# A gated mLSTM attention with a mixture of experts: TensorE's turn-back products placed behind both of the next tile's decays

### What is the reference?

```python
log_D = log_fg + jnp.transpose(ig, (0, 1, 3, 2))          # decays, lower triangle
max_log_D = jnp.max(log_D, axis=-1, keepdims=True)
D = jnp.exp(log_D - max_log_D)
qk = jnp.einsum('bhsd,bhtd->bhst', qh, kh) / jnp.sqrt(dh)
C = qk * D
normalizer = jnp.maximum(jnp.abs(C.sum(-1, keepdims=True)), jnp.exp(-max_log_D))
Cn = C / (normalizer + EPS)
h = jnp.einsum('bhst,bhtd->bhsd', Cn, vh)
mu, var = h.mean(-1), ((h - mu) ** 2).mean(-1)
hn = (h - mu) * rsqrt(var + EPS) * ln_scale
x = x + tanh(g_xattn) * hn
x = x + tanh(g_ffn) * mixture_of_experts(layernorm(x))
```

### What was edited?

`back` of tile r-1 moves behind decay 1 of tile r+1 in TensorE's order, and ScalarE's `square` of tile r-1 moves behind the exponential of that decay. No instruction is added or removed.

```diff
@@ tensor, step @@
                 if not is_last:
                     ring_free(use(next2(r)))
                     decay(i, r + 1, 0, bank(r, next2(r)))
-                if r >= 1:
-                    back(i, r - 1, use(OUT))
                 if not is_last:
                     ring_free(use(next2(r) + 1))
                     decay(i, r + 1, 1, bank(r, next2(r) + 1))
+                if r >= 1:
+                    back(i, r - 1, use(OUT))
@@ scalar, step @@
                 if not is_last:
                     exps(r + 1, 0, use(next2(r)), bank(r, next2(r)))
+                if not is_last:
+                    exps(r + 1, 1, use(next2(r) + 1), bank(r, next2(r) + 1))
                 if r >= 1:
                     square(i, r - 1)
-                if not is_last:
-                    exps(r + 1, 1, use(next2(r) + 1), bank(r, next2(r) + 1))
```

### What does the profiler show before the change?

The page is one execution under the profiler, slowest core; times in us unless marked ns, Lnnn a source line. Parts: engine busy times, 40 slices in busy tenths (PEclk is TensorE's granted clock), DMA queues, the critical chain, the costliest instruction groups (busy, mean ns, idle before and its releaser), DMA issues.

```text
span 788.6 us, 20116 instructions
## 1 busy us (share of the span) xinstructions
PE 685.6 (87%) x7407; PEld 597.4 (76%) x7408; DVE 506.3 (64%) x992; ACT 409.3 (52%) x848; POOL 391.4 (50%) x594
## 2 busy tenths in 40 slices
PE   0785069999999886789999999999999999999994
PEld 0553057777777765678889998999999999999993
DVE  4762846777777787966338787533557666676750
ACT  0766246676666665544454232223556666666662
POOL 2111347888878875632111534132246675757654
PEclk9999579999999999999999999999999999999998
DMA  7982363544545721286761313243678787988854
GB/s 247 297 293 69 138 208 110 182 136 152 157 140 181 236 83 54 84 306 240 265 206 54 108 54 107 55 98 105 190 225 225 233 234 244 232 258 219 254 142 57
DMA packets 90726, 135.66 MB, mean 172 GB/s; under 512 B 16720, under 2 KB 44112, under 8 KB 90672
## 3 DMA queue, kind: packets, MB, share of 16 engines
q1 hardware_dynamic: 74128, 107.41, 41.7%
q0 software_dynamic: 7168, 17.04, 11.0%
q10 hardware_dynamic: 9376, 10.49, 4.2%
HBM read 92.32 MB, written 34.21 MB: 160 GB/s over the span
## 4 chain that ended last, share of the span: by engine, by line
PE 65%; DVE 7%; ACT 5%; DMA 4%; issue 2%; POOL 2%; SPq 0%; POOLq 0%; ACTq 0%; DVEq 0%
PE psH L1229 30%; PE psY L1249 15%; PE psO L702 4%; PE psQ L660 4%; PE ring L645 3%; PE ring L670 2%; ACT dec L744 2%; PE ring L676 2%; PE psT L1209 2%; DMA xT<-over13l 1%; DMA out<-ystage,sidx 1%; ACT state L757 1%; DMA amr<-am 1%; PE psR L1276 1%; DVE xl L1478 1%
## 5 line engine op out<-in xcount | busy, mean ns | idle before, releaser
L1229 PE MATMUL psH<-xh,w13h 128*128 128x256 f32 (+1 forms) x768 | 220.5, 287 | 2.8 <-issue 2.8
L1229 PE MATMUL psH<-xh,w13l 128*128 128x256 f32 (+1 forms) x768 | 215.2, 280 | 0.0
L1229 PE MATMUL psH<-xl,w13h 128*128 128x256 f32 (+1 forms) x768 | 214.9, 280 | 0.0
L1721 POOL TENSOR_TENSOR hl<-sg,hh 128x256 fp32r<-128x256 f32 (+1 forms) x96 | 79.4, 833 | 178.2 <-ACT hh L1352 177.7
L1229 PEld LDWEIGHTS psH<-xh,w13h 128*128 128x128 f32 (+1 forms) x768 | 137.8, 179 | 10.9 <-issue 10.0
L1229 PEld LDWEIGHTS psH<-xl,w13h 128*128 128x128 f32 (+1 forms) x768 | 138.0, 180 | 0.8
L1229 PEld LDWEIGHTS psH<-xh,w13l 128*128 128x128 f32 (+1 forms) x768 | 137.8, 179 | 0.0
L1347 ACT ACTIVATE sg<-psH 128x256 f32<-128x256 f32 (+1 forms) x96 | 36.4, 379 | 126.5 <-PE psH L1229 125.8
L1484 DVE TENSOR_TENSOR sg<-sg,psH 128x256 f32<-128x256 f32 (+1 forms) x96 | 39.9, 416 | 94.2 <-ACT sg L1347 94.2
L744 ACT ACTIVATE dec<-ring 128x512 f32<-128x512 f32 x128 | 74.0, 592 | 26.9 <-PE ring L648 26.2
L821 DVE SCALAR_TENSOR_TENSOR dec<-psQ,dec 128x512 f32<-128x512 f32 x128 | 79.3, 680 | 6.9 <-PE psQ L660 6.2
(11 more groups left out here) (224 smaller groups left out, 1397.5 us busy)
## 6 DMA issues: line engine op xcount, KB each, us to landing
raw<-w13T SPq DMA_DIRECT2D x64, 352.0 KB, 4.4
gcT<-ctxT ACTq DMA_DIRECT2D x8, 1024.0 KB, 5.8
kT<-ctxT SPq DMA_DIRECT2D x16, 512.0 KB, 5.6
ctxs<-ctx SPq DMA_DIRECT2D x16, 512.0 KB, 3.7
xn<-xnorm SPq DMA_DIRECT2D x16, 512.0 KB, 4.0
out<-xres SPq DMA_DIRECT2D x16, 512.0 KB, 4.8
raw<-w2T SPq DMA_DIRECT2D x16, 512.0 KB
qst<-qT_all SPq DMA_DIRECT2D x14, 512.0 KB, 6.4
```

Of the source, the lines that this page charges most:

```text
L1229: last = nc.tensor.matmul(psH[m][0:n, v, :], w[wp][:, c, col:col + n], x[xp][:, c, :], start=(c == 0 and k == 0), stop=(c == DC - 1 and k ...
L1721: nc.gpsimd.tensor_tensor(hs[u.p][1][0:n, m, :], sg[0:n, m, :], hs[u.p][0][0:n, m, :].bitcast(F32), ALU.subtract).then_inc(hl_ready, 1)
```

### How fast was the old version?

| | before |
|---|---|
| time, median of 3 runs | 794.55 us (789.97 to 797.62) |
| time of the profiled execution | 790.37 us |
| its span | 788.6 us |
| TensorE busy | 685.6 us (87%) |
| VectorE busy | 506.3 us (64%) |
| ScalarE busy | 409.3 us (52%) |
| GpSimd busy | 391.4 us (50%) |
| TensorE busy from 200 to 240 us, inside the attention | 36.34 us of 40 |
| granted clock from 200 to 240 us | 1.00 |

### What was expected?

TensorE was taken as nearly full in the attention. About 5 us from the later `gather_state` and about 1 us from `queries` behind `back` made about 6 us more; forecast 800.5 us, range 793 to 806.

### What happened to the run time?

Change in run time: +0.86%.

The kernel after took 800.79 us (median of 13 runs, 795.39 to 803.24), the one before 792.09 us (13 runs, 789.63 to 797.81) beside it. The ratio is 1.0086, with a 95% interval of 1.0062 to 1.0109: slower by 0.9%. (The two medians alone differ by 8.70 us, 1.1%, just above the interval; 0.86% of 792.09 is 6.8 us.)

A forecast was written before the change was run, and what follows sets the result against it.

The forecast's parts named there:

- both terms of the sum: Later `gather_state`, about 5 us, and `queries` directly behind `back`, about 1 us; together about 6 us more.
- The wait of `gather_state`: In odd steps it needs the `psO` that `take` has read: 0.33 us later, over 16 batches about 5 us.
- `queries` directly behind `back`: On TensorE, float32 behind float32 without a bf16 decay between: 0 to 0.15 us a tile, about 1 us in all.
- The idle 0.27 us behind `outT`: TensorE's idle time ahead of `back`; decay 1 cannot fill it, as it waits for the same `outT`.
- The earlier exponential: ScalarE's exponential of decay 1 comes earlier, but nothing waited for it; no size given.
- The way to the other side: TensorE changes between float32 and bf16 once less per tile; 0.2 us saved in 32 tiles, over 6 us, gives 793 us.

### Why was the prediction right in its time, and where it was wrong?

The measured outcome was 800.79 us, slower by 0.86% (0.62 to 1.09%); forecast were 800.5 us, with a range of 793 to 806. The direction was right, and the time lies in the range. But both terms of the sum were too small, one had the wrong cause, and that the time was met to 0.3 us was partly luck.

**The main cause.** In the loop two tiles take 12.96 us where they took 12.32, 0.64 us more. Two delays make it up. In the step without `gather_state` TensorE itself takes 0.21 us longer. In the step with it, `gather_state` starts 0.43 us later, because `back`, the square and `take` ahead of it are that much later; TensorE's own 0.21 us lie beneath this. With the change made and `take` shortened, so that TensorE no longer idles ahead of `gather_state`, two tiles still took 12.72 us: 0.40 us are TensorE's own, about 0.2 in each step, and 0.24 us are the wait on top.

TensorE's part comes from decay 1 going ahead of `back`: its small corner product, 32 rows, used to start in the same instant as the 32-row products of `queries`, and now stands alone between the 128-row groups of the decay and of `back`. From the first group behind `outT` to `queries` TensorE took 1.33 us before and 1.54 after. With that product alone moved between two 128-row groups in the kernel before, this stretch took the same 1.54 us, two tiles took 12.72 us, and the kernel ran at a ratio of 1.0045 (1.0016 to 1.0075). With the change made but the product put back beside `queries`, the stretch took 1.29 us, two tiles took 12.45 us and the ratio was 1.0001 (0.9970 to 1.0032). What goes with the cost is how often TensorE changes between 128-row and 32-row groups in that stretch. With one change up to the start of `queries` it took 1.33 and 1.29 us, with three it took 1.54 and 1.54.

The Trainium skill, TensorEngine Tiling (Array Packing), section Tiling Modes, Key Properties, says that changing the tiling mode, and not just the tile, drains TensorE, and that different tiles can load weights and multiply in parallel. The traces here agree with what a reader can see of it: two changes more go with 0.21 us more, and in the kernel before the corner product and `queries` start together. The drain itself is in no row.

**The wait of `gather_state`: right in its mechanism, 0.33 us forecast and 0.43 measured.** The prediction said that `back`, the square and `take` come 0.45 us later, that `gather_state` alone has no slack, and that it would start 0.33 us late, once in each of 16 batches, about 5 us. In the two pairs of tiles that follow each other in the loop it started 3.31 and 3.40 us behind the first group after `outT`, where in the same pairs before it was 2.88 and 2.97: 0.43 us late in both. The prediction took 0.12 us of the 0.15 between the end of `take`'s third instruction and `gather_state` as room. There was none: from the start of that instruction to `gather_state` it is 0.23 us in the one pair and 0.32 in the other, in the kernel before as in the one after. Over 16 batches 0.43 us are 6.9 us, not 5.

Not all of it is new idle time, as TensorE itself reaches that point 0.21 us later. The trace after shows 3.1 us of idle time, about 0.2 us a batch (the list of waits of the kernel after, 100 to 320 us; engine, tile, line, what ended the wait: total, times, longest; L690 is `gather_state` and L838 the third instruction of `take`):

```profile
PE psO L690 <- DVE sm L838: 3.1, 15, 0.2
```

With `take`'s first product halved, which ends `take` earlier, two tiles took 0.24 us less.

**`queries` directly behind `back`, 0 to 0.15 us a tile, about 1 us in all: wrong in cause and size.** It was put down to float32 behind float32. When the corner product stood between `back` and `queries`, that hand-over went only from 1.10 to 1.06 us. When it stood directly behind `back` in the kernel before, with bf16 work between `back` and `queries`, the full 0.21 us was lost all the same. TensorE's own part is 0.40 us for two tiles. The prediction let it show in one of the two steps only, about 1 us in all. What shows beside the 0.43 us of the other step is the full 0.21 us of the step without `gather_state`, 3.4 us over 16 batches.

**What was luck.** By the pitch of the loop the two terms, forecast as 5 and 1 us, are 6.9 and 3.4. The forecast time was still met, for two reasons that the prediction did not give. It added its 6 us to 794.55 us, the median of 3 runs, while the kernel before took 792.09 us in the 13 runs beside the kernel after. And the whole difference, 6.8 us by the ratio (4.9 to 8.6) and 8.7 us between the medians, is less than the 10 us that the loop's pitch, from one execution of each kernel, would give over 16 batches.

**What was right besides.** The idle 0.27 us behind `outT` was not filled: the first group behind it waits 0.28 us in the trace after. The earlier exponential helped nobody: with TensorE's order alone changed, and ScalarE's as before, the loop took the same 12.96 us. ScalarE's order alone, with TensorE's as before, made two tiles take 13.12 us and the ratio 1.0112 (1.0076 to 1.0149), as the square then waits for decay 1 and its exponential, and TensorE idles 0.75 us ahead of `gather_state`.

**The way to the other side did not open.** It was that one change less between float32 and bf16 would save 0.2 us a tile. The new order in fact has two such changes less in a tile, as the decays stand together and `back` and `queries` do, and nothing was saved: from `back` it took 1.10 us both to a float32 and to a bf16 group of 32 rows. The changes that matter here are those between row groupings, and the new order has two more.

**What closes the account.** With the corner product beside `queries` and `take` shortened, but decay 1 still ahead of `back`, two tiles took 12.31 us, and the ratio was 1.0013 (0.9990 to 1.0035). The 0.21 us divide, by the starts of neighbouring groups, into about 0.1 us for one more hand-over from 128 to 32 rows (`back` to the next group 1.10 us instead of 1.01, the decay to the next group 0.33 instead of 0.23) and 0.11 us from the corner product to the 128-row group behind it. That it is the row shape, and not another property of this one product, was read from these hand-overs: no run gave the corner product 128 rows. Nor was it tested apart what the weight load costs that no longer starts ahead of its product.

### What carries over to other kernels?

Before moving a group of TensorE, list the row shape of each product at its new and old edges: a tiny 32-row product was free here beside other 32-row products and cost 0.21 us where it parted two 128-row groups. Where a moved group feeds a chain over other engines that hands a buffer back, compare both paths to the meeting point, for the loss there is the longer of the two (0.43 us here) and not their sum. A gap between two instructions of a chain is not room: if it stays the same when the chain moves, it belongs to the hand-over. Where a loop turn holds more than one pair of tiles, compare like pairs: here they differ by 0.09 us. The mean time from one iteration to the next at a fixed instruction told kernels apart by tenths of a microsecond, where whole runs of one kernel differ by several microseconds; two kernels of the same TensorE order both gave 12.96 us.

### What was not expected of the hardware?

A bf16 product of 32 rows and 24 columns, recorded at 0.18 us, cost nothing when it stood next to 32-row products (a decay handed over to `queries` in 0.32 us with it between and in 0.33 without), and about 0.2 us a tile for the whole stretch when it stood between 128-row groups. The order of float32 and bf16 groups, on the other hand, changed at most a few hundredths: `back` to `queries` took 1.10 us directly and 1.06 us with a bf16 product between. Why it is 0.04 us less there stays open.
